# The time-step product of an audio tower in eight narrow passes, its partial sums added on VectorE

## The chip, the cores and the metric

The kernel runs on one NeuronCore of a Trainium2 chip. The metric is the device time of one execution in microseconds (us), the median over several executions. The core's engines work side by side, each on its own queue of instructions: TensorE (PE in the profile, with its loads of the stationary operand as PEld), VectorE (DVE), ScalarE (ACT), GpSimd (POOL), and SyncE (SP), which issues most transfers. They wait for each other by counting semaphores. TensorE's clock has two levels, 1.2 and 2.4 GHz; the profile gives the granted clock as a share of the upper one.

## The reference

The input is 32 sequences of 256 steps of 64 channels. Three blocks follow each other. The first is a convolution of 9 taps to 128 features, scaled by the norm of its window, then tanh, bias and relu; 248 steps a sequence are left, 7936 rows in all. The second is a Mamba-2 layer behind a layer norm, added to its input. The third is a mixture of 16 experts with two chosen for each row, a shared expert and a last feed-forward layer, also added. The change touches the second block, and of that the time step `dt`:

```python
zxbcdt = x @ in_proj_w                       # 128 -> 644 columns
z   = zxbcdt[..., :256]
xBC = zxbcdt[..., 256:640]
dt  = zxbcdt[..., 640:]                      # 4 columns, one for each head
...
dt = jax.nn.softplus(dt + dt_bias)
decay = jnp.exp(dt * A)                      # A = -exp(A_log)
dtx = dt[..., None] * xh
h = dec_t[:, :, None, None] * h + dtx_t[..., None] * B_t[:, None, None, :]
```

## The kernel before, in words

The program has three blocks of code, one after the other. The first holds the convolution, the Mamba layer, the shared expert and the choice of experts; the second the experts; the third the last layer. The change lies in the first.

That block takes the 32 sequences as 16 units of two sequences, 496 rows each. It is written out as 22 steps `t`. In step `t`, unit a = t is in the convolution, unit b = t - 1 in the projections, unit c = t - 2 in the scan over time, and unit d = t - 3 in the shared expert and the router. Each engine has its own list of calls for a step, in an order that is written by hand; nothing is reordered later. From t = 3 to t = 15 all four units are in flight.

The rows of a unit stand transposed in `hnT`, 128 features by 2 x 248 rows (with 3 rows of padding), as a pair: `hi`, the values rounded to the 32-bit format that TensorE streams fast (fp32r), and `lo`, the rest. The projection weights `w_in` (128 x 644) are such a pair too. `product` makes one product of two pairs with three matmuls: hi x hi, hi x lo and lo x hi, added up in PSUM (lines 547 to 549 in the profile).

For the time step the rows are wanted on the partitions, so `hnT` is the stationary operand there. `dt_projection` works on four chunks of 124 rows; for each it runs `product` with columns 516 to 643 of `w_in`, 128 columns, into bank 1 of PSUM at column 128 j. Of these 128 only the last four, columns 640 to 643, are time steps. The semaphore `pd_ready` tells VectorE that they are there.

On VectorE, `dt_first` adds the bias to the 4 x 4 numbers a partition into `uu` and tells TensorE by `dtu_ready` that bank 1 is free; it also waits for `dtu_ready` itself, so that the next instruction reads what was written. Then it writes -|uu| into `nab`, for the exponential on GpSimd (`exp_of`). `dt_rest`, later in the step, forms the softplus from it.

The names that the text speaks of, in TensorE's order in a step: `decays(c, 0)` (L682, transposes), `scores(c, 0)` (L665, L667), `dt_projection(b)`, `bc_projection(b)` (128 x 496, behind the time step), `x_transposes(a)` (L557), `projection(b, 0)`, `conv(a, b)` (the convolution, `xT` and `tokw`; it waits for `xT_ready` and `dtu_ready`), `hh_transposes(d)` (L735), `mix(c, 0)` (L699, L701), `conv_rows(a)` (L590, transposes of the convolution's result, which ScalarE copies at L844), then the rest, with `output(c)` (L711), `hn_transposes(a)` (L600) and `row_sums(c)` (L720) at the end. VectorE's: `long_scans(c, 0)` (L1240), `dt_first(b)` (L1191 and L1198), `x_rest(a)` (L1168, writes `xT_lo`), `short_scans` and `decayed_scores` (L1248, L1257, L1259), `bc_taps(b)` (L1221), `dt_rest(b)`, and much later `hn_rest(a)` (L1173), `residual(c)` (L1288) and `new_stats(c)`. ScalarE's between them: `bc_silu(b)` (L906, L907), `convT_copy(a)` (L844). The weights are split into pairs once, at the start: `high_part(n)` on ScalarE (L954) and `low_part(n)` on VectorE (L1395).

Of the kernel before, what the change touches and what calls it, by code (L numbers as in the profile page):

```python
# [68 lines left out]
def later(eng, counter, value):  # L69

    if not isinstance(value, int) or value > 0:
        eng.wait_ge(counter, value)


def audio_tower(nc, x2, tok_kernel, tok_bias, in_proj, conv_w, conv_b, dt_bias, A_log, D_skip, norm_w,
                out_proj, ln_g, ln_b, router_w, router_b, ew1, eb1, ew2, eb2, sw1, sb1, sw2, sb2,
                ffg, ffb, fw1, fb1, fw2, fb2, out):
    fp32 = mybir.dt.float32
    bf16 = mybir.dt.bfloat16
    i32 = mybir.dt.int32  # L80
    ALU = mybir.AluOpType
    ACT = mybir.ActivationFunctionType
    AX = mybir.AxisListType
# [5 lines left out]
    F = 128  # L89
    CH = L // 2  # L90
# [3 lines left out]
    NH, HD, NS = 4, 64, 64  # L94
# [27 lines left out]
    with ctx:  # L122
# [20 lines left out]
        dtb = sb("dtb", [CH, NH])  # L143
# [58 lines left out]
        arena_at = nc.sbuf_base  # L202
        arena = sb("arena", [128, ARENA])

        pos = [0]
# [31 lines left out]
        def take_pair(name, shape):  # L237


            n = 1  # L240
            for k in shape[1:]:
                n *= k
            pair = []
            for part in ("hi", "lo"):
                pos[0] += pos[0] % 8 and 8 - pos[0] % 8
                pair.append(nc.alloc_sbuf_tensor_at(f"{name}_{part}", shape, mybir.dt.float32r,
                                                    offset=arena_at + 4 * pos[0]))
                pos[0] += n
                assert pos[0] <= ARENA, pos[0]
            return pair  # L250
# [41 lines left out]
        uu = take(CH, 16)  # L292
        nab = take(CH, 16)
# [25 lines left out]
        tokw2 = take_pair("tokw", [128, 5, F])  # L319
        w_in2 = take_pair("w_in", [F, 644])  # L320
        w_tap2 = take_pair("w_tap", [F, KC, 256])
        hnT2 = [take_pair(f"hnT{q}", [128, 2, L + PADL]) for q in range(2)]
        routed_at = pos[0]

# [54 lines left out]
        psum = ctx.enter_context(nc.psum_tensor("psum", [128, 8, 512], fp32))  # L379
# [61 lines left out]
        S = namedtuple("S", s)(**s)  # L441
# [27 lines left out]
        with nc.Block() as block:  # L469
# [74 lines left out]
            def _(pe):  # L544
                def product(o, stationary, moving, start, stop):

                    nc.tensor.matmul(o, stationary[0], moving[0], start=start, stop=False)  # L547
                    nc.tensor.matmul(o, stationary[0], moving[1], start=False, stop=False)  # L548
                    return nc.tensor.matmul(o, stationary[1], moving[0], start=False, stop=stop)
# [55 lines left out]
                def dt_projection(b, t):  # L605
                    pe.wait_ge(S.hnT_ready, b + 1)
                    pe.wait_ge(S.tanh_done, b + 1)
                    later(pe, S.moe_ready, t - 3)
                    for j in range(4):
                        t0 = PADL + CH * (j % 2)  # L610

                        last = product(psum[0:CH, 1, 128 * j:128 * j + 128],
                                       [v[:, j // 2, t0:t0 + CH] for v in hnT2[b % 2]],
                                       [v[:, 516:644] for v in w_in2], True, True)
                    last.then_inc(S.pd_ready, 1)

                def bc_projection(b):
# [175 lines left out]
                for t in range(STEPS):  # L793
                    a, b, c, d = at(t, 0), at(t, 1), at(t, 2), at(t, 3)
# [33 lines left out]
                for n in range(6):  # L828
                    last = nc.tensor.transpose(psum[0:1, 1 + n // 4, n % 4 * 128:(n % 4 + 1) * 128],
                                               entry[:, n:n + 1], ident[:, :])  # L830
# [3 lines left out]
            def _(act):  # L834
# [116 lines left out]

                def high_part(n):
                    full, (hi, lo) = splits[n]
                    nc.scalar.activation(hi, full, ACT.Copy).then_inc(hi_ready, 1)  # L954

                act.wait_ge(warm, 1)
                nc.scalar.activation(warm_out[:, :], warm_in[:, :], ACT.Silu)
                for t in range(STEPS):
                    a, b, c, d = at(t, 0), at(t, 1), at(t, 2), at(t, 3)
# [200 lines left out]
            def _(dve):  # L1160
                V = nc.vector

                def own(ins):
                    link(dve, S.dve_link, ins)
# [23 lines left out]

                def dt_first(b):
                    dve.wait_ge(S.pd_ready, b + 1)  # L1190
                    ins = V.tensor_tensor(uu.rearrange("p (j h) -> p j h", h=NH),  # L1191
                                          psum[0:CH, 1, :].rearrange("p (j n) -> p j n", n=128)
                                          [:, :, 124:128],
                                          dtb[:, :].unsqueeze(1).broadcast_to([CH, 4, NH]), ALU.add)
                    ins.then_inc(S.dtu_ready, 1)
                    dve.wait_ge(S.dtu_ready, b + 1)
                    later(dve, S.exp_ready, b)
                    V.scalar_tensor_tensor(nab, uu, -1.0, uu, ALU.mult, ALU.min)\  # L1198
                        .then_inc(S.nab_ready, 1)
# [192 lines left out]
                def low_part(n):  # L1392
                    full, (hi, lo) = splits[n]
                    dve.wait_ge(hi_ready, n + 1)
                    V.tensor_tensor(lo, full, hi.bitcast(fp32), ALU.subtract).then_inc(splits_ready, 1)  # L1395

                V.memset(warm_in[:, :], 0.0).then_inc(warm, 1)
# [17 lines left out]
                for k in range(KC):  # L1415
                    last = V.tensor_tensor(w_tap[:, k, :], w_in[:, DI:DI + 256], cwv[:, k, 0:256], ALU.mult)
# [6 lines left out]
                for c in range(2):  # L1423
                    last = V.tensor_scalar(w_out[:, c, :], w_out[:, c, :], nw[:, c:c + 1], None, ALU.mult)
# [4 lines left out]
                for t in range(STEPS):  # L1429
                    a, b, c, d = at(t, 0), at(t, 1), at(t, 2), at(t, 3)  # L1430
# [352 lines left out]
```

## Time and profile before

| | |
|---|---|
| three runs | 1093.04, 1100.23 and 1109.55 us; median 1100.23 us |
| profiled execution | 1105.42 us, span from first to last instruction 1103.6 us, mean granted clock 0.923 |
| TensorE busy (loads of the stationary operand) | 937.7 us, 85% (789.1 us, 72%) |
| VectorE busy | 721.3 us, 65% |
| ScalarE busy | 492.9 us, 45% |
| GpSimd busy | 602.7 us, 55% |

The busy shares are of the whole span, and the stages differ. The first block of code ends at about 610 us; from 130 to 525 us its steps follow each other evenly. Matmuls are pipelined, so TensorE's busy time says when it had something in flight, not that it ran at its peak. In a timeline, the first column is the start of an instruction in us from the start of the span, the second its duration in us; where several of one line follow each other they stand in one row, with their count. The difference of two starts is what an instruction costs in a stream; its duration, which overlaps the next, is longer.

### The profile page before, as it was taken

To read this page: it belongs to the slowest core of one execution; us is meant where nothing else is said; L and a number is where in the kernel's file an instruction comes from. 1 tells how busy PE (TensorE), PEld (TensorE's weight loads), DVE (VectorE), ACT (ScalarE), POOL (GpSimd) and SP (SyncE) were. 2 spreads that over 40 slices of the span, in tenths; PEclk is the share of its full clock that TensorE was granted. 3 is DMA by queue.
4 is the path that set the end of the run, shared out by engine and by line. 5 is a ranking of instruction groups with operands and counts; after the bars stand their busy time and mean duration, and the time that the engine had idled before them with its cause. 6 is when DMAs were issued, how large, how long until landed. Compare 5 with 4: busy or idle time off the path is not lost. (4 is left out here: it accounts for less than half of the span.)

```text
span 1103.6 us, 22566 instructions
## 1 busy us (share of the span) xinstructions
PE 937.7 (85%) x6251; PEld 789.1 (72%) x6252; DVE 721.3 (65%) x2098; ACT 492.9 (45%) x1209; POOL 602.7 (55%) x632
## 2 busy tenths in 40 slices
PE   4698999999999999999964049999999999398887
PEld 3577777777787778777743049999999989166665
DVE  5366787887968888786863225555555555488884
ACT  3332554445445444454423025555555555154443
POOL 5543545776757777575657415555555545233342
PEclk9896998999989999998966569999999999699999
DMA  8200000110000010000174112222222221223331
GB/s 180 70 10 10 10 2 10 29 29 30 24 16 24 24 30 29 13 18 15 46 224 149 52 51 64 55 64 59 60 67 62 63 61 44 74 59 92 96 86 37
DMA packets 72012, 58.97 MB, mean 53 GB/s; under 512 B 19136, under 2 KB 61435, under 8 KB 71952
## 3 DMA queue, kind: packets, MB, share of 16 engines
q1 hardware_dynamic: 63408, 41.88, 14.4%
q0 software_dynamic: 8544, 16.34, 4.6%
q8 instruction: 31, 0.51, 0.2%
q14 instruction: 29, 0.24, 0.1%
HBM read 35.62 MB, written 23.81 MB: 54 GB/s over the span
## 5 line engine op out<-in xcount | busy, mean ns | idle before, releaser
L1568 POOL DMA_INDIRECT y_tokens<-arena x139 | 158.7, 1142 | 160.0 <-DVE arena L1591 113.0
L1555 ACT ACTIVATE arena<-psum,arena 128x128 f32<-128x128 f32 x556 | 159.0, 369 | 134.8 <-PE psum L1529 131.3
L1529 PE MATMUL psum<-arena 128*128 128x128 f32 x1112 | 157.2, 285 | 7.2 <-issue 2.9
L1529 PEld LDWEIGHTS psum<-arena 128*128 128x128 f32 x1112 | 136.4, 193 | 18.1 <-issue 11.3
L1542 PE MATMUL psum<-arena 128*128 x1112 | 147.8, 275 | 0.4 <-ACT arena L1555 0.4
L1129 POOL DMA_INDIRECT x_slots<-arena,idx x128 | 128.8, 1006 | 34.5 <-issue 34.5
L1583 DVE COPY arena<-arena 128x644 f32 x139 | 69.2, 498 | 111.4 <-issue 59.4
L1542 PEld LDWEIGHTS psum<-arena 128*128 128x128 f32 x1112 | 136.0, 193 | 0.6 <-issue 0.6
L1240 DVE TENSOR_TENSOR_SCAN arena<-psum,arena 124x496 f32<-124x496 f32 x64 | 72.5, 1175 | 28.9 <-PE psum L682 28.9
L1742 ACT ACTIVATE arena<-psum,b_f 128x496 f32<-128x496 f32 x64 | 43.2, 675 | 59.7 <-PE psum L1723 59.7
L1591 DVE TENSOR_TENSOR arena<-psum,arena 128x128 f32<-128x128 f32 x139 | 40.6, 292 | 39.9 <-issue 18.6
L1099 POOL TENSOR_TENSOR arena<-arena 128x496 f32<-128x496 f32 x32 | 39.8, 1245 | 46.1 <-DVE arena L1268 46.1
L1633 POOL TENSOR_TENSOR rs<-ve,minus_half 124x4 f32<-124x4 f32 x16 | 16.3, 1019 | 88.9 <-DVE ve L1675 88.9
L1715 PE MATMUL psum<-w_f,arena 128*124 128x128 f32 x512 | 59.7, 275 | 1.6 <-ACT arena L1742 1.3
L1715 PEld LDWEIGHTS psum<-w_f,arena 128*124 128x124 f32 x512 | 57.1, 187 | 5.4 <-issue 2.8
L1681 DVE TENSOR_SCALAR arena<-arena,mv,rs 124x128 f32<-124x128 f32 x64 | 48.3, 814 | 18.1 <-POOL rs L1633 18.1
L1586 DVE TENSOR_SCALAR arena<-psum,lng,lnb 128x128 f32<-128x128 f32 x139 | 56.4, 406 | 5.4 <-PE psum L1536 5.3
L1723 PE MATMUL psum<-arena,w_f 128*128 128x496 f32 x128 | 58.7, 604 | 0.9 <-ACT arena L1733 0.9
L1536 PE MATMUL psum<-ident,arena 128*128 128x128 f32 x139 | 38.4, 276 | 23.2 <-DMA arena<-x_slots 23.2
L547 PE MATMUL psum<-hnT_hi,w_tap_hi 128*128 128x496 f32 x128 | 57.1, 446 | 0.0
L548 PE MATMUL psum<-hnT_lo,w_tap_hi 128*128 128x496 f32 x128 | 53.6, 419 | 0.0
L1073 POOL TENSOR_TENSOR arena<-euler,arena 124x16 f32<-124x16 f32 x16 | 46.4, 2902 | 12.3 <-DVE arena L1198 11.9
(255 smaller groups left out, 2153.6 us busy)
## 6 DMA issues: line engine op xcount, KB each, us to landing
arena<-x_slots SPq DMA_DIRECT2D x139, 64.5 KB, 1.8
arena<-y_tokens SPq DMA_DIRECT2D x16, 448.0 KB
arena<-in_x SPq DMA_DIRECT2D x16, 256.0 KB, 2.9
out_tokens<-arena SPq DMA_DIRECT2D x16, 224.0 KB
arena<-in_ew SPq DMA_DIRECT2D x1, 2304.0 KB
y_tokens<-arena POOLq DMA_INDIRECT x139
x_slots<-zero_src SPq DMA_DIRECT2D x33, 64.5 KB, 3.0
moe_all<-in_x SPq DMA_DIRECT2D x4, 512.0 KB, 7.0
```

Of the source, the lines that this page charges most:

```text
L547: nc.tensor.matmul(o, stationary[0], moving[0], start=start, stop=False)
L548: nc.tensor.matmul(o, stationary[0], moving[1], start=False, stop=False)
L1129: nc.gpsimd.indirect_dma_start(out=x_slots, out_offset=bass.IndirectOffsetOnAxis(ap=idx[g % 2][:, col:col + 1], axis=0), in_=x_st[u % NXS] ...
L1240: V.tensor_tensor_scan(L0.rearrange("p h t -> p (h t)")[:, g * 2 * L:(g + 1) * 2 * L], psum[0:CH, 5 + g, 0:2 * L], diag2.rearrange("p h t ...
L1529: last = nc.tensor.matmul(psum[:, 2 + b.q % 2, k * 128:(k + 1) * 128], w1_blk[b.q % 4][:, k * 128:(k + 1) * 128], hT[b.q % 2], start=True, ...
L1542: last = nc.tensor.matmul(psum[:, 4 + c.q % 2, 0:F], EHT[c.q % 2][:, k * 128:(k + 1) * 128], w2[:, ds(at + k * F, F)], start=(k == 0), sto ...
L1555: last = nc.scalar.activation(EHT[t.q % 2][:, k * 128:(k + 1) * 128], psum[:, 2 + t.q % 2, k * 128:(k + 1) * 128], ACT.Silu, bias=w1_blk[t ...
L1568: nc.gpsimd.indirect_dma_start(out=y_tokens, out_offset=bass.IndirectOffsetOnAxis(ap=xb[t.q][:, F:F + 1].bitcast(i32), axis=0), in_=YO[t.q ...
L1583: nc.vector.tensor_copy(w1_blk[t.q % 4], w1[:, ds(at, EW)]).then_inc(X.w1_ready, 1)
L1586: nc.vector.tensor_scalar(hT[t.q % 2], psum[:, t.q % 2, 0:BLK], lng[:, 0:1], lnb[:, 0:1], ALU.mult, ALU.add).then_inc(X.hT_ready, 1)
L1715: last = nc.tensor.matmul(psum[0:CH, 5, j * F:(j + 1) * F], FH[:, k, j * CH:(j + 1) * CH], w_f2[:, k, :], start=(k == 0), stop=(k == NF - 1))
L1723: nc.tensor.matmul(psum[:, 1 + k, 0:UT], w_f1[:, k * 128:(k + 1) * 128], fhT, start=True, stop=True).then_inc(D.up_psum, 1)
```

## The change

Eight columns `w_dt` are added, 128 x 8 in fp32r, between the weights and `hnT`. In setup ScalarE writes the rounded time-step weights (columns 640 to 643 of `in_proj`) into the first four of them, and VectorE the rest into the other four. `dt_projection` then runs two matmuls a chunk in place of three: `hi` with all eight columns, which gives hi x hi and hi x lo side by side, and `lo` with the first four, which gives lo x hi. Nothing is added up in PSUM: each chunk has twelve columns there, three partial sums for each head. On VectorE a reduction adds the three into `nab`, which is free there, and gives `dtu_ready`; a second instruction, behind a wait on VectorE's own semaphore, adds the bias into `uu`. The bias add had read PSUM itself before.

```diff
+        pos[0] += pos[0] % 8 and 8 - pos[0] % 8
+        w_dt = nc.alloc_sbuf_tensor_at("w_dt", [F, 8], mybir.dt.float32r, offset=arena_at + 4 * pos[0])
+        pos[0] += 8
         hnT2 = [take_pair(f"hnT{q}", [128, 2, L + PADL]) for q in range(2)]
...
-                        last = product(psum[0:CH, 1, 128 * j:128 * j + 128],
-                                       [v[:, j // 2, t0:t0 + CH] for v in hnT2[b % 2]],
-                                       [v[:, 516:644] for v in w_in2], True, True)
+                        hi, lo = [v[:, j // 2, t0:t0 + CH] for v in hnT2[b % 2]]
+                        nc.tensor.matmul(psum[0:CH, 1, 128 * j:128 * j + 8], hi, w_dt[:, :], start=True, stop=True)
+                        last = nc.tensor.matmul(psum[0:CH, 1, 128 * j + 8:128 * j + 12], lo, w_dt[:, 0:4],
+                                                start=True, stop=True)
                     last.then_inc(S.pd_ready, 1)
...
+                    if n == 1:
+                        nc.scalar.activation(w_dt[:, 0:4], full[:, 640:644], ACT.Copy)
                     nc.scalar.activation(hi, full, ACT.Copy).then_inc(hi_ready, 1)
...
                     dve.wait_ge(S.pd_ready, b + 1)
-                    ins = V.tensor_tensor(uu.rearrange("p (j h) -> p j h", h=NH),
-                                          psum[0:CH, 1, :].rearrange("p (j n) -> p j n", n=128)
-                                          [:, :, 124:128],
-                                          dtb[:, :].unsqueeze(1).broadcast_to([CH, 4, NH]), ALU.add)
-                    ins.then_inc(S.dtu_ready, 1)
+                    V.tensor_reduce(nab.rearrange("p (j h) -> p j h", h=NH),
+                                    psum[0:CH, 1, :].rearrange("p (j n) -> p j n", n=128)[:, :, 0:12]
+                                    .rearrange("p j (g h) -> p j h g", h=NH), AX.X, ALU.add).then_inc(S.dtu_ready, 1)
                     dve.wait_ge(S.dtu_ready, b + 1)
+                    own(V.tensor_tensor(uu.rearrange("p (j h) -> p j h", h=NH),
+                                        nab.rearrange("p (j h) -> p j h", h=NH),
+                                        dtb[:, :].unsqueeze(1).broadcast_to([CH, 4, NH]), ALU.add))
                     later(dve, S.exp_ready, b)
...
+                    if n == 1:
+                        V.tensor_tensor(w_dt[:, 4:8], full[:, 640:644], w_dt[:, 0:4].bitcast(fp32), ALU.subtract)
                     V.tensor_tensor(lo, full, hi.bitcast(fp32), ALU.subtract).then_inc(splits_ready, 1)
```

On VectorE, from the long scans of a step to its taps, this was the order before (`arena` holds most buffers, `uu` and `nab` among them):

```order
L1240 SCALAR_TENSOR_TENSOR arena<-psum,arena 124x496 x2
L1191 TENSOR_TENSOR arena<-psum,dtb 124x16
L1198 SCALAR_TENSOR_TENSOR arena<-arena 124x16
L1168 TENSOR_TENSOR xT_lo<-psum,xT_hi 128x512
L1248 SCALAR_TENSOR_TENSOR arena<-psum,ident 124x124 x4
L1257 TENSOR_TENSOR arena<-arena,psum 124x992
L1259 TENSOR_TENSOR arena<-arena,psum 124x496
L1221 SCALAR_TENSOR_TENSOR arena<-psum,cw_bc,arena 128x2x247
```

And this is the order of the changed kernel at the same place (its lines are numbered six or seven higher):

```order
L1247 SCALAR_TENSOR_TENSOR arena<-psum,arena 124x496 x2
L1197 TENSOR_REDUCE arena<-psum 124x16
L1201 TENSOR_TENSOR arena<-arena,dtb 124x16
L1205 SCALAR_TENSOR_TENSOR arena<-arena 124x16
L1174 TENSOR_TENSOR xT_lo<-psum,xT_hi 128x512
L1255 SCALAR_TENSOR_TENSOR arena<-psum,ident 124x124 x4
L1264 TENSOR_TENSOR arena<-arena,psum 124x992
L1266 TENSOR_TENSOR arena<-arena,psum 124x496
```

One instruction more stands ahead of `xT_lo`; nothing changes places.

## Rows read from the trace of the kernel before

**Rows 1.** Timeline of PE over one step and to the next L590s.
```profile
273.28 0.65 PE L590 MATMUL psum<-ident,arena 128*124 128x128 f32 x4 [1.42 <-ACT arena L844]
...
288.68 0.59 PE L600 MATMUL psum<-ident,arena 124*128 124x124 f32 x4
289.10 0.93 PE L720 MATMUL psum<-ones_col,arena 128*124 128x1 f32 x8
289.89 1.04 PE L682 MATMUL psum<-ident,arena 124*124 124x124 f32 x8
...
291.76 0.32 PE L547 MATMUL psum<-w_in_hi,hnT_hi 128*124 128x128 f32 x1
...
293.11 0.45 PE L547 MATMUL psum<-hnT_hi,w_in_hi 128*128 128x496 f32 x1
...
297.87 0.49 PE L547 MATMUL psum<-xT_hi,tokw_hi 128*128 128x496 f32 x1 [0.70 <-DVE xT_lo L1168]
...
304.83 0.65 PE L590 MATMUL psum<-ident,arena 128*124 128x128 f32 x4 [1.43 <-ACT arena L844]
...
339.90 0.65 PE L590 MATMUL psum<-ident,arena 128*124 128x128 f32 x4 [1.43 <-ACT arena L844]
```

**Rows 2.** Timeline of DVE in that step.
```profile
292.05 1.12 DVE L1288 SCALAR_TENSOR_TENSOR h_all<-psum,arena,h_all 124x128 f32<-124x128 f32 x4 [1.16 <-POOL arena L1105]
...
296.86 0.15 DVE L1191 TENSOR_TENSOR arena<-psum,dtb 124x16 f32<-124x16 f32 x1
297.04 0.17 DVE L1198 SCALAR_TENSOR_TENSOR arena<-arena 124x16 f32<-124x16 f32 x1
297.14 0.68 DVE L1168 TENSOR_TENSOR xT_lo<-psum,xT_hi 128x512 fp32r<-128x512 f32 x1
...
300.78 2.26 DVE L1221 SCALAR_TENSOR_TENSOR arena<-psum,cw_bc,arena 128x494 f32<-128x494 f32 x3
```

**Rows 3.** Timeline of ACT in that step.
```profile
303.07 0.62 ACT L906 ACTIVATE arena<-arena 64x496 f32<-64x496 f32 x1 [2.90 <-DVE arena L1221]
...
304.22 0.56 ACT L844 ACTIVATE arena<-psum 128x496 f32<-128x496 f32 x1
```

**Rows 4.** Waits, 100 to 500 us: total us, times, longest us.
```profile
PE psum L590 <- ACT arena L844: 15.7, 11, 1.4
...
PE psum L547 <- DVE xT_lo L1168: 7.7, 12, 0.7
```

**Rows 5.** DVE prices: one line's ns (min/median/max), and two neighbours of the timeline.
```profile
L1343 DVE TENSOR_REDUCE arena<-arena x9: 219/285/287, 159.3 to 600.5; 124x8 f32<-124x128 f32 x7, 124x4 f32<-124x64 f32 x2
...
304.41 0.18 DVE L1211 TENSOR_TENSOR arena<-arena 124x16 f32<-124x16 f32 x1
304.63 0.18 DVE L1213 SCALAR_TENSOR_TENSOR arena<-arena 124x16 f32<-124x16 f32 x1
```

**Rows 6.** Timelines of the first steps and of setup, DVE and PE.
```profile
67.45 0.69 DVE L1168 TENSOR_TENSOR xT_lo<-psum,xT_hi 128x512 fp32r<-128x512 f32 x1 [1.39 <-ACT xT_hi L838]
...
98.07 0.47 PE L547 MATMUL psum<-w_in_hi,hnT_hi 128*124 128x128 f32 x1
...
100.61 0.72 PE L547 MATMUL psum<-hnT_hi,w_in_hi 128*128 128x496 f32 x1
...
14.72 1.23 DVE L1395 TENSOR_TENSOR w_tap_lo<-h_all,w_tap_hi 128x1024 fp32r<-128x1024 f32 x1 [0.30 <-ACT w_tap_hi L954]
```

**Rows 7.** Windows: us, busy us of PE, PEld, DVE, ACT, POOL, granted clock, DMA.
```profile
176.00:184.00 8.00, 8.00 (x39) 7.12 (x38) 6.33 (x17) 1.29 (x4) 5.77 (x5) 0.57 0.00 0
...
504.00:512.00 8.00, 8.00 (x38) 7.21 (x37) 6.39 (x18) 1.11 (x3) 5.79 (x5) 0.57 0.00 1
288.68:293.11 4.43, 4.42 (x38) 4.02 (x37) 3.13 (x11) 2.12 (x5) 2.52 (x3) 1.00 0.08 21
```

**Rows 8.** Timeline of PE, bf16 products at the lower clock.
```profile
307.73 0.86 PE L787 MATMUL psum<-arena,ones_sq 124*124 124x112 bf16 x7
308.44 0.35 PE L789 MATMUL psum<-seen,ones_sq 124*124 124x128 bf16 x1
```

## The prediction

> **What bounds the kernel now.** The change sits in the first of three stages, so I read that stage alone, in the timeline of each engine over one step of it (the page's chain of waits ends in the last stage and says nothing here). TensorE looks like the bound: it is busy 85% of the span. The step shows otherwise. The row transposes of the time convolution (L590) start at 273.28 and again at 304.83, so a step takes 31.55 us [rows 1]. TensorE runs without a named pause from 273.28 up to the products at 293.11, and then pauses twice: 0.70 us before the time convolution at 297.87, for xT_lo from VectorE, and 1.43 us before L590 at 304.83, for the copy of ScalarE at L844 [rows 1]. The twelve products of the change start at 291.76, and what follows them starts at 293.11: 1.35 us, in front of the first of these two pauses [rows 1].
>
> What ends the first pause? VectorE starts the residual at 292.05, released by GpSimd, and none of its rows from there to xT_lo carries an idle bracket: it reaches the first small operation of the time step (L1191) at 296.86 and xT_lo (L1168) at 297.14, ready some 0.7 us later, when TensorE starts [rows 2]. The time-step product had ended more than 3 us before L1191 took it up. The second pause hangs on the same engine: VectorE ends the taps (L1221) at 300.78 + 2.26 = 303.04; ScalarE, which had stood idle 2.90 us for that, starts L906 at 303.07, then L907 and L844, which ends at 304.78 [rows 2, 3]; L590 starts at 304.83.
>
> So the loop that sets a step is: TensorE from L590 to the hidden-row transposes (L600, 288.68), then ScalarE, VectorE and GpSimd round to 292.05, VectorE to 303.04, ScalarE, and TensorE again. **The removed products lie beside this loop; the added VectorE work lies on it.** It is no single step: between 100 and 500 us TensorE waited 12 times for xT_lo, 7.7 us in all (0.64 each), and 11 times for L844, 15.7 us in all (1.43 each) [rows 4]. The twelve are the steps in which all four units are in flight.
>
> **The change, part by part.**
>
> *TensorE, taken off.* Twelve products of 128 columns take 1.35 us, 0.112 us each [rows 1]. Eight come in their place, each with the same 124-column stationary operand and eight or four columns. No row has that form. Nearest in shape are the eight one-column products of L720, whose starts lie (289.89 - 289.10)/8 = 0.099 us apart [rows 1]: with next to nothing to stream, loading the stationary operand still takes its time. Upper bound: 0.112, as now. Lower bound: the bf16 products of L787, also with 124 stationary columns, stand (308.44 - 307.73)/7 = 0.101 us apart where the clock was at its lower level [rows 8], so 0.05 us at the upper one, if the rounded operands load like bf16. I take 0.099, because L720 too has four-byte operands: 8 x 0.099 = 0.79 us, a saving of 0.56 us a step (0.45 to 0.95).
>
> The Trainium skill, "TensorE: Matmul & The Clock Gate", section "Wait — 56ns, not 53.3ns?", has matmuls with few columns start as closely as about 25 ns apart; by that the eight would take an estimated 0.2 us and a step would save 1.15 us. The 0.099 us of L720 [rows 1] speak against it for a product that loads its own stationary operand.
>
> In the twelve full steps this saving is worth nothing: the B and C projection, the input transposes, the first projection and the rest of TensorE's queue move up, and the wait for xT_lo grows from 0.64 to about 1.2 us. What hides it is VectorE's run from 292.05; if that cover were gone, the saving would come out in full (first rival).
>
> *VectorE, put on.* L1191, an add of 16 numbers a partition with 0.18 us from its start to the next [rows 2], becomes a reduction of 48 numbers to 16, then an add of 16 behind a semaphore wait on the same engine. The add: L1211 has that size and wait, 304.63 - 304.41 = 0.22 us to the next start [rows 5]. The reduction: the page's reductions at L1343 take 0.219 us over 64 numbers and 0.285 over 128 [rows 5], so 0.20 for 48 by that slope, and 0.03 of wait. Added: 0.23 + 0.22 - 0.18 = 0.27 us. Low end: the reduction at the price of L1191 and the add at 0.20, that is 0.20; high end: the reduction as long as one of 128 numbers, 0.32 with its wait, that is 0.36. Every part of it delays xT_lo, and behind it the scans, the taps and ScalarE's three operations, so L590 shifts by the same 0.27, once a step: 12 x 0.27 = +3.2 us (2.4 to 4.3).
>
> What is queued behind the new wait is xT_lo, for which TensorE waits, as counted. The time-step exponential on GpSimd gets its input 0.27 us later; its result is asked for only after the taps, past 303.04, so that costs nothing while it ends before. TensorE's wait on dtu_ready is given by the reduction in place of the add, long before it matters.
>
> *The first steps.* There VectorE is not yet full. In the second step with a time-step product xT_lo waits 1.39 us for ScalarE, which waits for TensorE [rows 6]; in the third the clock is low and the twelve products take 100.61 - 98.07 = 2.54 us [rows 6]; in the first it is low as well. Here the saving counts: 3 x 0.5 = -1.5 us (-1.4 to -2.9). In the last step only VectorE's part counts: +0.2 (0 to 0.4).
>
> *Setup.* One copy of four columns on ScalarE and one subtraction of four on VectorE, about 0.2 us each. VectorE waits 0.30 us for ScalarE between its two larger subtractions [rows 6], which covers its own; ScalarE waits for VectorE there. Zero; 0.2 us once if the cover fails. The eight floats of w_dt move later buffers by 32 bytes; the split of the expert weights into two loads stays at expert 9.
>
> **Sum:** 3.2 - 1.5 + 0.2 = +1.9 us (-0.5 to +3.3). Against the profiled execution's 1105.42 us that is 1107.3. That execution lies 5.2 us above the median of the three runs, 1100.23; from the median I forecast **1102 us**, no change.
>
> **The rivals.**
>
> *TensorE sets the step after all.* For it: 85% busy, and pauses that are short against a step. Against it: both pauses in each of the full steps [rows 4]. Then all 16 steps save 0.56 us: 9 us, 1091 us. Chance 0.13. If besides the stationary operands load at the bf16 price [rows 8], 16 x 0.95 = 15 us: 1085. Chance 0.04. By the 25 ns of the page named above it would be an estimated 16 x 1.15 = 18 us, 1082.
>
> *The clock falls at a new place: the one that ends on the other side.* In four of the twelve full steps the granted clock fell to its lower level, with means of 0.53 to 0.57 over the 8 to 11 us from the fall, the first and last at 176 and 504 [rows 7]; such a step takes 339.90 - 304.83 = 35.07 us, 3.5 more than 31.55 [rows 1]. Each time TensorE had just been through half-height products, the wait for L844 and transposes. Around the time-step product it does much the same: transposes, one-column products and scores from 288.68, then at 291.76 the twelve products of 128 columns [rows 1], and there the clock held at 1.00 [rows 7]. With eight narrow ones that thin stretch ends at about 292.55 in place of 291.76, 3.9 us long in place of 3.1. If the clock falls there, the projection and the convolution behind it run at half speed; the two pauses, now 1.2 and 1.4 us, take up part. At 3.5 us a fall at most, six more falls make 21 us and decide for slower; one in each full step would be +42, 1144 us. Chance 0.06. A few, one to three, would give up to +10, 1112; chance 0.17.
>
> The Trainium skill, same page, section "What's actually happening", holds that the low clock is the default and activity releases it. That is in line with where the four falls lie.
>
> *The four falls go.* With the step a little longer they may come elsewhere or not at all: -14 us, 1088. Chance 0.10. Nothing in the rows ties them to the time-step product.
>
> **How the numbers follow.** My forecast has 0.50, the rivals 0.13 + 0.04 + 0.06 + 0.17 + 0.10. The range 1090 to 1113 takes in the forecast with its bounds, the three runs' own spread (1093.04 to 1109.55), the first rival at its middle price and the few falls; it leaves out the many falls, the cheap loads and part of the lost falls, under 2 in 10. Two per cent, about what a measurement here can tell from no change, is 22 us: faster would need the cheap loads and lost falls together, 0.03; slower the falls in half the steps or more, 0.07; within, 0.90.
>
> **What the next profile would show.** Right: eight products about 0.1 us apart; the pause before the time convolution near 1.2 us, its releaser still xT_lo; 0.27 us more on VectorE between the scans and xT_lo; steps without a fall of 31.8 us. Wrong: a step without a fall shorter than 31.5 us with TensorE's pause no longer than 0.7 (TensorE was the bound), or a granted clock of 0.5 right behind the narrow products (the clock).

## The result, and the profile after

The changed kernel takes 1108.94 us, the median of 15 executions (1107.11 to 1112.09), against 1101.41 us for 15 of the kernel before (1092.48 to 1112.59): a ratio of 1.0092, interval 1.0063 to 1.0121. The ratio, here and below, is over the fast executions alone and is not that of the two medians (here 1.0068): without the three of before above 1109 us the means are 1109.05 and 1098.98. It is within 2%, inside the range forecast, but it is not nothing: the interval lies above 1, the loss is 7.5 us by the medians and about 10 by the ratio, and the sum had +1.9. The spread changes too: of before five of 15 lie between 1092 and 1094 us, of the changed kernel none below 1107. The profiled execution of the changed kernel took 1108.13 us. Three lines of its page, the span, the busy times, and the granted clock in 40 slices:

```profile
span 1106.2 us, 22456 instructions
PE 925.0 (84%) x6187; PEld 775.0 (70%) x6188; DVE 724.9 (66%) x2115; ACT 492.8 (45%) x1210; POOL 601.4 (54%) x632
PEclk9899999998999899989866579999999999699999
```

TensorE has 12.7 us less to do, VectorE 3.6 more; the span grew by 2.6. Now the step, in the timeline of TensorE, from one L593 (L590 before) to the next:

```profile
235.66 0.66 PE L593 MATMUL psum<-ident,arena 128*124 128x128 f32 x4 [1.43 <-ACT arena L848]
...
254.62 0.27 PE L616 MATMUL psum<-w_dt,hnT_hi 128*124 128x8 f32 x1
254.75 0.25 PE L617 MATMUL psum<-w_dt,hnT_lo 128*124 128x4 f32 x1
254.86 0.25 PE L616 MATMUL psum<-w_dt,hnT_hi 128*124 128x8 f32 x1
...
255.40 0.25 PE L617 MATMUL psum<-w_dt,hnT_lo 128*124 128x4 f32 x1
255.51 0.47 PE L550 MATMUL psum<-hnT_hi,w_in_hi 128*128 128x496 f32 x1
...
260.84 0.50 PE L550 MATMUL psum<-xT_hi,tokw_hi 128*128 128x496 f32 x1 [1.26 <-DVE xT_lo L1174]
...
267.79 0.65 PE L593 MATMUL psum<-ident,arena 128*124 128x128 f32 x4 [1.43 <-ACT arena L848]
```

The eight products take 255.51 - 254.62 = 0.89 us, 0.11 each: as much each as the wide ones did [rows 1]. So the saving is 1.35 - 0.89 = 0.46 us, and the pause before the time convolution is 1.26 us where it was 0.70. The wait behind it still ends with `xT_lo`, and the pause before L593 is unchanged. The waits say the same over many steps (of before [rows 4]; here from 97 to 497 us: total us, times, longest):

```profile
PE psum L593 <- ACT arena L848: 17.1, 12, 1.4
PE psum L550 <- DVE xT_lo L1174: 14.5, 11, 1.5
```

That is 14.5/11 = 1.32 us for each wait for `xT_lo`, against 0.64. What VectorE does ahead of it in the step shown, where before there were 0.28 us from L1191 to L1168 [rows 2]:

```profile
257.40 2.26 DVE L1247 TENSOR_TENSOR_SCAN arena<-psum,arena 124x496 f32<-124x496 f32 x2
259.58 0.18 DVE L1197 TENSOR_REDUCE arena<-psum 124x16 f32<-124x48 f32 x1
259.80 0.18 DVE L1201 TENSOR_TENSOR arena<-arena,dtb 124x16 f32<-124x16 f32 x1
260.01 0.17 DVE L1205 SCALAR_TENSOR_TENSOR arena<-arena 124x16 f32<-124x16 f32 x1
260.10 0.68 DVE L1174 TENSOR_TENSOR xT_lo<-psum,xT_hi 128x512 fp32r<-128x512 f32 x1
```

From 259.58 to 260.10 are 0.52 us: 0.24 more, each of the two small operations 0.21 to 0.22 us to the next start. From one time-step product to the next the full steps without a fall of the clock alternate between 31.38 and 32.03 us before, and between 31.63 and 32.27 after: 0.24 to 0.25 longer.

**The clock.** Among the twelve full steps three, where before four, have a fall right behind the L593 transposes; they take 34.8 to 35.4 us, 3.2 more than the same step without one. In two others the clock falls at a place where it never fell before, at the end of the eight products (0.7 us after the first starts). The window of the first (its length, busy us of PE, PEld, DVE, ACT and POOL, granted clock, DMA), and TensorE's rows in it:

```profile
290.00:294.00 4.00, 4.00 (x17) 3.40 (x17) 3.88 (x18) 1.36 (x2) 3.35 (x4) 0.57 0.12 37
```

```profile
289.41 0.27 PE L616 MATMUL psum<-w_dt,hnT_hi 128*124 128x8 f32 x1
...
290.45 0.76 PE L550 MATMUL psum<-hnT_hi,w_in_hi 128*128 128x496 f32 x1
...
293.76 0.39 PE L550 MATMUL psum<-hnT_hi,w_tap_hi 128*128 128x496 f32 x1
...
295.80 0.45 PE L550 MATMUL psum<-xT_hi,tokw_hi 128*128 128x496 f32 x1
```

The first matmul of the B and C projection takes 0.76 us for 0.47, at 293.76 a matmul of that size is back at 0.39, and the time convolution starts 295.80 - 289.41 = 6.39 us after the products, against 260.84 - 254.62 = 6.22 without a fall. It carries no idle bracket: the fall used up the pause. That step took 32.27 us, as one without a fall does.

**Where the span went**, by differences of starts in the two profiled executions: the first three steps -3.5 us (before had a granted clock of 0.53 from 87 to 105 us, after 0.91 from 88 to 106), the twelve full ones -1.6 (the longer step +2.9, against one fall less and shorter ones), from the last time-step product to the first transposes of the expert loop +3.3 (granted clock 0.72 there against 0.74), the expert loop +3.4, the rest +1.0: +2.6. The expert loop is the surprise: the change has no line in it. It runs over 139 blocks of tokens with eight bodies to a pass, and VectorE copies each block's weights (L1583 before, L1592 after). One pass of eight of these copies before, and the start of the next:

```profile
717.55 0.50 DVE L1583 COPY arena<-arena 128x644 f32 x1 [0.63 <-DVE arena L1591]
719.89 0.50 DVE L1583 COPY arena<-arena 128x644 f32 x1 [1.07 <-issue]
...
730.07 0.50 DVE L1583 COPY arena<-arena 128x644 f32 x1 [0.75 <-issue]
...
734.08 0.50 DVE L1583 COPY arena<-arena 128x644 f32 x1 [0.64 <-DVE arena L1591]
```

And after:

```profile
718.26 0.50 DVE L1592 COPY arena<-arena 128x644 f32 x1 [1.30 <-issue]
719.85 0.50 DVE L1592 COPY arena<-arena 128x644 f32 x1 [0.58 <-DVE arena L1600]
...
735.08 0.50 DVE L1592 COPY arena<-arena 128x644 f32 x1 [1.20 <-issue]
```

Eight blocks take 734.08 - 717.55 = 16.53 us before and 735.08 - 718.26 = 16.82 after. In both, one copy of the eight stands late with nothing named ("issue"): 1.07 us before, 1.20 to 1.30 after. Counted from the loop's start it is the same one, the third of each eight (719.89 before, 718.26 after), and it is the copy right behind the loop's branch. Between the branch and this copy stands the load of the register that picks the block's expert (L1580 before, L1589 after), which the busy time leaves out. Its row ahead of the copy at 719.89 in the kernel before (ns: min/median/max), and ahead of the one at 718.26 in the changed one:

```profile
L1580 DVEq TENSOR_LOAD <-TABLE x1: 303/303/303, 719.0 to 719.0; - x1
```

```profile
L1589 DVEq TENSOR_LOAD <-TABLE x1: 528/528/528, 717.2 to 717.2; - x1
```

The load takes 303 ns before and 528 after. Over nine passes of the loop's middle the load at this place takes 303 ns on average before and 459 after. From the first to the last of the loop's transposes on TensorE it is 289.3 us before and 292.7 after.

### The profile page after: what moved, and what is told of

Same layout as the page of the kernel before. It is cut to its first block and busy times, and to the rows that moved or that the text cites. A ratio compares the mean times of both kernels' runs of the same rounds, so it can differ in the third digit from the quotient of the medians.

```text
span 1106.2 us, 22456 instructions
## 1 busy us (share of the span) xinstructions
PE 925.0 (84%) x6187; PEld 775.0 (70%) x6188; DVE 724.9 (66%) x2115; ACT 492.8 (45%) x1210; POOL 601.4 (54%) x632
## 5 line engine op out<-in xcount | busy, mean ns | idle before, releaser
L1592 DVE COPY arena<-arena 128x644 f32 x139 | 69.1, 497 | 111.6 <-DVE arena L1600 60.3
```

What stands on the lines that cost most here:

```text
L1592: nc.vector.tensor_copy(w1_blk[t.q % 4], w1[:, ds(at, EW)]).then_inc(X.w1_ready, 1)
```

## The experiments

Three questions: which half of the change carries the loss; whether the expert loop is slowed by the 32 bytes that `w_dt` moves later buffers, or by the 17 instructions that VectorE has more (2098 to 2115 on the page); and whether VectorE's chain is what sets the step. The table has every kernel's readings; times and ratios are against the kernel before, measured beside each (medians; ratio with interval). The step is one without a fall, the two lengths that alternate; "long" counts, of twelve, the steps with a fall at the old place in the profiled execution; "behind" those with one within 2.4 us of the start of the time-step product, in or right behind it; "pass" is eight copies in the expert loop.

| kernel | median us | before | ratio | step us | long | behind | pass us |
|---|---|---|---|---|---|---|---|
| before | | | 1 | 31.38/32.03 | 4 | 0 | 16.53 |
| after | 1108.94 | 1101.41 | 1.0092 (1.0063 to 1.0121) | 31.63/32.27 | 3 | 2 | 16.8 to 16.9 |
| e1_shift | 1104.82 | 1101.07 | 1.0024 (0.9983 to 1.0065) | 31.40/32.03 | 2 | 0 | 16.52 |
| e2_after_noshift | 1110.70 | 1101.07 | 1.0096 (1.0065 to 1.0127) | 31.64/32.27 | 2 | 1 | 16.8 |
| e3_dve_only | 1111.30 | 1101.07 | 1.0112 (1.0057 to 1.0167) | 31.63/32.26 | 5 | 0 | 16.8 |
| e4_pe_only | 1094.93 | 1101.07 | 0.9958 (0.9914 to 1.0002) | 31.40/32.03 | 2 | 1 | 16.5 |
| e5_pad17 | 1108.07 | 1104.49 | 1.0026 (0.9976 to 1.0076) | 31.40/32.02 | 3 | 0 | 16.8 to 16.9 |
| e6_after_pad47 | 1109.68 | 1104.49 | 1.0092 (1.0053 to 1.0130) | 31.65/32.29 | 3 | 2 | 16.8 |
| e7_accumulate | 1092.92 | 1104.49 | 0.9923 (0.9888 to 0.9958) | 31.38/32.02 | 0 | 6 | 16.52 |
| e8_scan_early | 1088.67 | 1104.49 | 0.9857 (0.9779 to 0.9934) | 30.55/30.99 | 3 | 0 | 16.5 |
| e9_after_trim | 1106.58 | 1104.02 | 1.0043 (1.0003 to 1.0083) | 31.64/32.28 | 4 | 1 | 16.52 |
| e10_after_pad239 | 1107.42 | 1104.02 | 1.0053 (1.0006 to 1.0099) | 31.63/32.27 | 3 | 1 | 16.59 |
| e11_scan_accumulate | 1086.56 | 1104.02 | 0.9871 (0.9815 to 0.9927) | 30.55/30.99 | 0 | 6 | 16.53 |

### e1_shift: the buffers alone

```diff
+        pos[0] += pos[0] % 8 and 8 - pos[0] % 8
+        pos[0] += 8
         hnT2 = [take_pair(f"hnT{q}", [128, 2, L + PADL]) for q in range(2)]
```

> The kernel before with eight unused floats a partition at the place of w_dt, so that every later buffer lies 32 bytes further on; nothing else. Theory (moved buffers slow the expert block): its 139 blocks take about 292.7 us from the first to the last transpose, as in the changed kernel, in place of 289.3; steps of the first block stay at 31.4 and 32.0 us; total +3.4 us. Rival (the expert block varies by itself, or by where the code lies): no change beyond the spread of the kernel before, 1092 to 1113 us.

Steps and passes are those of before. What the run adds is the spread: its profiled execution has a span of 1093.3 us with two long steps, the one of before 1103.6 us with four and a longer low clock in the first steps. The twelve full steps take 386.98 us against 394.39 and the first three 96.60 against 99.33, together 10.1 of these 10.3 us. The mean granted clocks say the same of other executions of before: of the 29 measured beside e1 the eight under 1095 us have 0.933 to 0.942, the eleven above 1104 us 0.914 to 0.927. So the falls move the executions of before between 1092 and 1112 us, in the main.

### e2_after_noshift: the change without moving a buffer

```diff
         arena = sb("arena", [128, ARENA])
+        w_dt = sb("w_dt", [F, 8], mybir.dt.float32r)
...
-        pos[0] += pos[0] % 8 and 8 - pos[0] % 8
-        w_dt = nc.alloc_sbuf_tensor_at("w_dt", [F, 8], mybir.dt.float32r, offset=arena_at + 4 * pos[0])
-        pos[0] += 8
```

> The changed kernel with w_dt behind all other buffers, so that none of them moves. Moved buffers: expert block back to 289.3 us, steps of the first block stay at 31.6 and 32.3, total about 3.4 us under the changed kernel (1105.5 by the medians). Rival (not the buffers): expert block about 292.7, total as the changed kernel, 1109.

The loss is the same (1.0096), and the expert loop takes 292.6 us. With e1 this clears the 32 bytes.

### e3_dve_only: the reduction, with the wide products kept

Its result goes into `nab` and isn't used.

```diff
                     dve.wait_ge(S.pd_ready, b + 1)
+                    own(V.tensor_reduce(nab.rearrange("p (j h) -> p j h", h=NH),
+                                        psum[0:CH, 1, :].rearrange("p (j n) -> p j n", n=128)[:, :, 116:128]
+                                        .rearrange("p j (g h) -> p j h g", h=NH), AX.X, ALU.add))
```

> The kernel before with VectorE's part alone: a reduction of 48 numbers to 16 with a wait behind it stands ahead of the bias add; its result is not used; the twelve wide products stay. Theory (VectorE's chain sets the step): every step without a fall of the clock 0.25 us longer, 31.6 and 32.3 us, TensorE's pause before the convolution about 0.9 us in place of 0.64; total +3 us. Rival (TensorE sets the step): steps stay at 31.4 and 32.0, total unchanged.

TensorE's waits for `xT_lo`, from 100 to 500 us:

```profile
PE psum L547 <- DVE xT_lo L1168: 10.4, 12, 1.0
```

The pause is 10.4/12 = 0.87 us each, against 0.64 before: with nothing taken from TensorE, VectorE's 0.25 us comes back as pause. This part alone gives the longer step (+0.25), the slower pass and the whole loss (1.0112).

### e4_pe_only: the narrow products, with the add as before

`w_dt` lies behind all other buffers here, as in e2, and so it does in e7 and e11.

```diff
-                    V.tensor_reduce(nab.rearrange("p (j h) -> p j h", h=NH),
...
+                    ins = V.tensor_tensor(uu.rearrange("p (j h) -> p j h", h=NH),
+                                          psum[0:CH, 1, :].rearrange("p (j n) -> p j n", n=128)
+                                          [:, :, 0:4],
+                                          dtb[:, :].unsqueeze(1).broadcast_to([CH, 4, NH]), ALU.add)
```

> TensorE's part alone: the eight narrow products, but VectorE adds the bias to the first of the three partial sums only, in one instruction as before, so two partial sums are left out. Theory (TensorE has slack there): steps without a fall stay at 31.4 and 32.0 us, the pause before the convolution grows to about 1.1 us; about 1.5 us won in the first steps; total -1.5. Rival (TensorE sets the step): steps about 30.9 and 31.5, total -9 us. If the narrow products make the clock fall: some windows at 0.5 right behind them, as in the changed kernel (two of 12).

TensorE in two steps, around the time convolution:

```profile
223.69 0.27 PE L614 MATMUL psum<-w_dt,hnT_hi 128*124 128x8 f32 x1
...
229.81 0.49 PE L548 MATMUL psum<-xT_hi,tokw_hi 128*128 128x496 f32 x1 [1.15 <-DVE xT_lo L1172]
...
255.72 0.27 PE L614 MATMUL psum<-w_dt,hnT_hi 128*124 128x8 f32 x1
...
287.13 0.27 PE L614 MATMUL psum<-w_dt,hnT_hi 128*124 128x8 f32 x1
```

The saving is there, and turns into pause (1.15 us for 0.70): 255.72 - 223.69 = 32.03 and 287.13 - 255.72 = 31.41 us, the steps of before. Only the first three steps gain: 94.86 us from the first product to the fourth, against 96.60 in e1: -1.7 us. The median lies 6.1 us under that of before, with an interval that just reaches 1; where more than the 1.7 us would come from, no run shows.

### e5_pad17: seventeen idle instructions in VectorE's setup

```diff
                 V.memset(tokw[64:128, 4, :], 0.0).then_inc(tokw_padded, 1)
+                for n in range(17):
+                    V.memset(series.rearrange("p n k -> p (n k)")[:, n:n + 1], 0.0)
```

> The kernel before with 17 writes of one unused element added to VectorE's list in setup, where VectorE waits 4.4 us: as many more instructions of VectorE ahead of the expert block as in the changed kernel, and nothing else. Theory (where VectorE's expert loop lies in its code decides its pace): 139 blocks take 292.5 to 293.5 us in place of 289, a round of eight 16.8 in place of 16.53 us; steps of the first block stay at 31.4 and 32.0; total +3.5 us. Rival (the narrow products or the reduction slow the expert block in some other way): expert block 289, total unchanged.

The copies of one pass and the first of the next:

```profile
718.94 0.50 DVE L1585 COPY arena<-arena 128x644 f32 x1 [1.25 <-issue]
720.54 0.50 DVE L1585 COPY arena<-arena 128x644 f32 x1 [0.59 <-DVE arena L1593]
...
735.77 0.50 DVE L1585 COPY arena<-arena 128x644 f32 x1 [1.19 <-issue]
```

735.77 - 718.94 = 16.83 us, and the copy behind the branch stands late for 1.19 to 1.25 us, as after the change: its pattern, in a kernel whose time-step product is the old one. The whole loop takes 293.1 us. Seventeen instructions that run some 600 us earlier slow it by 3.8 us. The median's interval (0.9976 to 1.0076) holds both that and nothing; the pass is what shows it.

### e6_after_pad47: the change, with 64 instructions more than before

```diff
+                for n in range(47):
+                    V.memset(series.rearrange("p n k -> p (n k)")[:, n:n + 1], 0.0)
```

> The changed kernel with 47 such writes, so that VectorE has 64 more instructions ahead of the expert block than before. Theory (place of the code, in pieces that divide 64 instructions): expert block back to about 289 us, total 3.5 us under the changed kernel. Rival (a longer list as such): expert block 292.6 or more.

The pass stays at 16.84 us, so the pace does not come back with 64 instructions.

### e7_accumulate: narrow products that are summed in PSUM

Twelve products of four columns, and VectorE's one add as before, on columns 0 to 3.

```diff
-                        last = product(psum[0:CH, 1, 128 * j:128 * j + 128],
-                                       [v[:, j // 2, t0:t0 + CH] for v in hnT2[b % 2]],
-                                       [v[:, 516:644] for v in w_in2], True, True)
+                        hi, lo = [v[:, j // 2, t0:t0 + CH] for v in hnT2[b % 2]]
+                        last = product(psum[0:CH, 1, 128 * j:128 * j + 4], [hi, lo],
+                                       [w_dt[:, 0:4], w_dt[:, 4:8]], True, True)
```

> Twelve narrow products of four columns, three for each chunk, added up in PSUM; VectorE has its one bias add, as before. Theory: steps without a fall 31.4 and 32.0 us, expert block 289 us, about 1.5 us won in the first steps: 1 to 2 us under the kernel before. TensorE as the bound: little, the twelve still take 1.2 us. A chance of clock falls behind the narrow products, without cost, as in the changed kernel.

The costliest of its steps with a fall, by the starts of two time-step products, and a window in it (columns as above):

```profile
287.79 0.27 PE L548 MATMUL psum<-w_dt,hnT_hi 128*124 128x4 f32 x1
...
320.47 0.27 PE L548 MATMUL psum<-w_dt,hnT_hi 128*124 128x4 f32 x1
```

```profile
289.00:295.00 6.00, 6.00 (x18) 4.99 (x19) 5.85 (x22) 3.01 (x6) 5.25 (x8) 0.50 0.21 65
```

Faster, and by more than expected: 11.6 us. Steps and passes are those of before; what went are the long steps. In the twelve full ones there is none, and six have a fall at the products. Four of these cost nothing, and two, with a longer low clock, 0.7 and 0.8 us: the step shown takes 32.68 us for 32.02, another 32.17 for 31.38. The twelve executions lie between 1089.6 and 1095.6 us, where those of before spread from 1092 to 1111.

### e8_scan_early: VectorE's long scans taken ahead

The scans of the next unit run before the residual, not at the start of the next step; the products are the wide ones.

```diff
-                    if c is not None: long_scans(c, 0)
+                    if c == 0: long_scans(0, 0)
...
-                    if c is not None: mean_squares(c); residual(c)
+                    if c is not None:
+                        mean_squares(c)
+                        if c + 1 < UNITS: long_scans(c + 1, 0)
+                        residual(c)
```

> The kernel before with VectorE's first scan of a step moved ahead of the residual of the step that ends, into VectorE's wait of 1.16 us for GpSimd; TensorE and the time step are as before. Theory (VectorE's chain sets the step): steps without a fall about 1.1 us shorter, 30.3 and 30.9, with TensorE's pause before the convolution gone and the one before L590 still there; total -12 us. Rival (TensorE sets the step, or the pauses move elsewhere): less than 3 us.

TensorE, from the time-step product to the next:

```profile
259.46 0.32 PE L547 MATMUL psum<-w_in_hi,hnT_hi 128*124 128x128 f32 x1
...
264.69 0.40 PE L547 MATMUL psum<-xT_hi,tokw_hi 128*128 128x496 f32 x1
...
271.54 0.66 PE L590 MATMUL psum<-ident,arena 128*124 128x128 f32 x4 [1.42 <-issue]
...
290.05 0.32 PE L547 MATMUL psum<-w_in_hi,hnT_hi 128*124 128x128 f32 x1
```

The time convolution starts without a pause, and the step is 290.05 - 259.46 = 30.59 us. TensorE was given nothing and took nothing away: moving 2.2 us of VectorE's work from the chain into a place where VectorE waited (1.16 us before L1288 [rows 2]) shortens the step by 0.8 to 1.0 us. This is the direct test of what bounds the step.

### e9_after_trim: the change, with 16 instructions taken out of VectorE

```diff
                     dve.wait_ge(S.po_used, c + 1)
-                    V.memset(wait_carrier[:, :], 0.0)
                     for j in range(4):
```

> The changed kernel, with the sixteen one-element writes taken out that stand ahead of the second layer norm's statistics on VectorE (they only carry a wait, which the statistics can carry): VectorE has one instruction more than the kernel before ahead of the expert block, in place of 17. Theory (place of VectorE's code): expert block 289 us, a round of eight 16.53 us, about 3.5 us under the changed kernel, 1105; steps without a fall at most 31.6 and 32.3 us, less by what the writes took. Rival (something else in the changed kernel slows the experts): 292.6 us.

```profile
718.31 0.50 DVE L1591 COPY arena<-arena 128x644 f32 x1 [0.62 <-DVE arena L1599]
720.66 0.50 DVE L1591 COPY arena<-arena 128x644 f32 x1 [1.07 <-issue]
...
730.83 0.50 DVE L1591 COPY arena<-arena 128x644 f32 x1 [0.75 <-issue]
...
734.84 0.50 DVE L1591 COPY arena<-arena 128x644 f32 x1 [0.62 <-DVE arena L1599]
```

The pass is back at 734.84 - 718.31 = 16.53 us, with the copy behind the branch late by 1.07 us as before, while the step keeps its 0.25. In this execution the loop as a whole takes 291.2 us, since the clock falls once in it (one pass of 18.79 us where before has 17.16).

### e10_after_pad239: 239 more in setup, 256 more than before

```diff
+                for n in range(239):
+                    V.memset(L0.rearrange("p h t -> p (h t)")[:, n:n + 1], 0.0)
```

> The changed kernel with 239 writes of unused elements in VectorE's setup wait, 256 instructions more than before ahead of the expert block. If the place within pieces of 128 or 256 instructions decides: expert block 289 us. If the length of the list decides, or another period: 292.6 us or more. The writes may delay the first convolution by up to 2 us.

```profile
718.29 0.50 DVE L1594 COPY arena<-arena 128x644 f32 x1 [0.64 <-DVE arena L1602]
720.68 0.50 DVE L1594 COPY arena<-arena 128x644 f32 x1 [1.14 <-issue]
...
734.82 0.50 DVE L1594 COPY arena<-arena 128x644 f32 x1 [0.64 <-DVE arena L1602]
```

Passes of 16.53 to 16.61 us, 16.59 mostly, with the idle times nearly those of before (1.14 us for 1.07 behind the branch). The loop as a whole takes 292.2 us, since here too the clock falls once in it (a pass of 19.16 us). More instructions than after the change, and yet faster passes: what counts is where in VectorE's list the loop comes to lie, not how long the list is.

### e11_scan_accumulate: e7 and e8 together

```diff
-                    if c is not None: long_scans(c, 0)
+                    if c == 0: long_scans(0, 0)
...
+                        last = product(psum[0:CH, 1, 128 * j:128 * j + 4], [hi, lo],
+                                       [w_dt[:, 0:4], w_dt[:, 4:8]], True, True)
```

> The early scan together with the twelve narrow products added up in PSUM and one bias add. If VectorE still sets the step: as the early scan alone, 30.55 and 30.99 us a step. If TensorE has come onto the path there: up to 0.15 us a step less. Total 1085 to 1090 us, under every kernel so far but the early scan.

```profile
408.15 0.27 PE L548 MATMUL psum<-w_dt,hnT_hi 128*124 128x4 f32 x1
...
440.84 0.27 PE L548 MATMUL psum<-w_dt,hnT_hi 128*124 128x4 f32 x1
```

1086.56 us, ratio 0.9871, no long step, steps of 30.55 and 30.99 without a fall: the fastest median of these kernels, 22 us below the change. Six steps have a fall at the products. Five of them cost 0.1 to 0.5 us, but the one shown takes 440.84 - 408.15 = 32.69 us for 30.99, 1.7 more, with a granted clock of 0.52 from 409 to 416 us: the early scan has taken the pause before the time convolution away, and less of a fall is covered. From e8 (0.9857, four executions) it can't be told apart.

## Why the prediction was right or wrong

**Right: what bounds the step.** VectorE's chain from GpSimd's release to `xT_lo` and the taps sets it. e8 shortens that chain alone and the step follows; e4 shortens TensorE alone and the full steps don't move. The pause before the convolution was forecast at 1.2 us with the same releaser, and is 1.26.

**Right: VectorE's price.** 0.24 us a step against 0.27, twelve times +2.9 us; the two prices from neighbours [rows 2, 5] were good to 0.03 us.

**Right in sign: the first steps.** The narrow products alone gave -1.7 us there (e4 against e1), the whole change -0.5 to -1.2 (95.88, and 95.36 and 96.11 in e6 and e10, against 96.60), against -1.5: in e4 nothing is put on VectorE, and the forecast term took no account of VectorE's part in those steps.

**Off in size: the narrow product.** 0.11 us, not the 0.099 of the one-column products; the upper bound held and the saving is 0.46 us, not 0.56. Nothing hangs on it, since the saving is hidden. The Trainium skill, "TensorE: Matmul & The Clock Gate", section "LDWEIGHTS (loading the stationary operand)", has that load take its number of columns divided by 1.2, in ns, whatever the height; for 124 columns that is an estimated 103 ns. The trace agrees nearly, at 0.11 us a product with 4, 8 or 128 moving columns, and it speaks against the 25 ns that the prediction weighed.

**Wrong: "Setup ... Zero".** This is the step that failed. It priced the instructions at setup and the moved buffers, and both are indeed worth nothing: the first time-step product starts at 31.0 us in both profiles, and e1 and e2 clear the buffers. It had no term for what more instructions on VectorE do to code behind them. Seventeen more ahead of the expert loop shift the place of that loop in VectorE's list, and a pass of eight blocks goes from 16.53 to 16.82 us, 3.4 us over the loop in the profiled pair and 3.8 with e5's seventeen; taking sixteen out brings the pass back (e9). The prediction also read the first stage alone and left the last ones out as untouched by the diff.

With this term the sum would be about 2.9 - 0.7 + 0.2 + 3.6 = 6 us; the medians lie 7.5 apart, and by the ratio it is 10 (6.9 to 13.3). So 1.5 us by the medians, 4 by the ratio, stay without an account. Part of it may be falls: of the kernels with the reduction (the changed one, e2, e3, e6, e9, e10) no execution is under 1100 us, while before, e1, e4, e5, e7, e8 and e11 all have some. The pass does not explain that, since e9 and e10 have a fast one and e5 a slow one; why such executions are missing, no run shows. In the profiled pair the stretch between the last time-step product and the expert loop took 3.3 us more (125.5 against 122.2). That does not go with the change: e6 has 122.8, and e5, without any of it, 125.2.

**Wrong: the price of a fall at the new place.** The rival had the clock fall behind the narrow products, at up to 3.5 us each, with the pauses taking up part. (A fall at the old place costs 3.2, not 3.5: steps of two lengths alternate, and the prediction set a longer one with a fall against a shorter one without.) It fell there, in two of twelve steps, and cost nothing: the pauses took up all of it (295.80 without an idle bracket, a step of 32.27 us). In the table such falls come with narrow products alone; the four profiled kernels with an edit and the wide products (e1, e3, e5, e8) have none, nor has before.

**Half wrong: "Nothing in the rows ties [the four falls] to the time-step product."** In e7 and e11, with narrow products and no more work on VectorE, no long step is left, and that, not TensorE's saving, makes e7 faster than before (its twelve full steps take 381.9 us in the profiled execution, those of before 394.4). In e2, e4 and the changed kernel, with narrow products too, two or three stay. So something ties them; what, the runs don't say. e7's products take TensorE as long as the wide ones did (0.11 us, twelve of them), and its steps have the same length, which leaves what runs in them as the difference. This stays open.

**The median.** 1108.94 us against 1102, 6.9 too low: 3.4 to 3.8 of it are the expert loop, 0.8 the first steps, and 1.2 that the forecast began at 1100.23, the median of three executions; over fifteen it is 1101.41. That the sum against the profiled execution gave 1107.3 and the profiled execution after took 1108.13 is luck: that of before held one long step more and a longer low clock in its first steps, which hid the slower expert loop.

## What to carry to other kernels

Find the engine whose chain sets the loop before pricing what another engine saves: here 0.46 us a step taken from the busiest engine turned into pause, and 0.24 us put on an engine at 65% came out in full. An edit that adds instructions to an engine also moves every later loop in that engine's list, so look at the stages without an edit as well, and try the same edit with as many idle instructions. To make a product with a large stationary operand cheaper, take away products, not moving columns (from 128 of them to 4, nothing changed here); and to gain here, move work out of the chain, as e8 does.

## What the runs showed of the hardware that was not expected

**The place of a loop in an engine's list sets its pace.** The same loop on VectorE took 16.53 us a pass with as many instructions ahead of it as before or one more (seven kernels), 16.8 to 16.9 with 16, 17 or 64 more (five), and 16.59 with 256 more (one). The copy behind the loop's branch stands idle 1.07 us in the first group, 1.2 to 1.3 in the second and 1.13 in the last. The Trainium skill, "Runtime: NRT & Kernel Launch", section "Instruction fetch mechanics", has an engine's instructions come in blocks of 256 and a taken branch out of the two blocks at hand wait for a fetch. The trace agrees in part: 256 instructions more (e10) bring back all but 0.06 us of the pace. But the page lists 60 instruction packets over the whole execution, before and after alike, and from 690 to 950 us, where each pass has its late copy, it has none. These are all the queues there before:

```profile
q1 hardware_dynamic: 16778, 8.08, 12.4%
q0 software_dynamic: 3936, 7.09, 8.2%
```

So a fetch in each pass is not seen. What is seen to grow between the branch and the copy is the register load, 303 ns before and up to 528 after; why it takes longer there stays open.

**A fall of the clock can be free.** Six of e7's twelve full steps and two of the changed kernel's have the granted clock near half behind the time-step product, at a cost between nothing and 0.8 us, since a pause follows that TensorE would have spent waiting. In e11, without that pause, the costliest takes 1.7 us. The falls of before come right behind the row transposes (L590), and three of them make a step 3.2 us longer, the fourth 4.4.

**Narrow products are no cheaper than wide ones here.** With 124 stationary columns a product starts 0.11 us after the one before it, with 4, 8 or 128 moving columns alike.
